# A normalising instruction of VectorE with another operand form, and 32 tokens' products one scan step earlier

## What was changed

The layer norm's instruction takes `rstd` (one value per partition) as a second tensor source that is read again and again with a step of zero, and no longer as a second per-partition scalar; mean and result are as before. The first product of tokens 64 to 95 stands behind scan step 99 and not behind step 100. Step 99 thereby loses its `occupy`, and step 115 gets one in place of its product.

```diff
-FIRST_FROM, SECOND_FROM, THIRD_FROM = 67, 100, 122
+FIRST_FROM, SECOND_FROM, THIRD_FROM = 67, 99, 122
...
                 for b in blocks(s, i):
-                    nc.vector.tensor_scalar(norm_slot(s, i, key)[:, b, :], src[:, b, :], moments[:, n, b, 0:1],
-                                            (rstd_c[:, i % 2] if key == "c" else rstd[:, n])[:, b:b + 1], ALU.subtract,
-                                            ALU.mult).then_inc(normed, 1)
+                    by = (rstd_c[:, i % 2] if key == "c" else rstd[:, n])[:, b:b + 1]
+                    nc.vector.scalar_tensor_tensor(norm_slot(s, i, key)[:, b, :], src[:, b, :], moments[:, n, b, 0:1],
+                                                   by.broadcast_to([P, D]), ALU.subtract, ALU.mult).then_inc(normed, 1)
```

## What the kernel has to compute

```python
def _layer_norm(x, g, b):                      # (L0, L1, L2, L3 alike)
    m = jnp.mean(x, axis=-1, keepdims=True)
    v = jnp.mean((x - m) ** 2, axis=-1, keepdims=True)
    return (x - m) * jax.lax.rsqrt(v + EPS) * g + b
...
xn = _layernorm(x, g2, beta2)
U = (xn @ W_in.T + b_in) @ Bmat
def step(s, u_t):
    s = jax.nn.silu(s @ A.T) + u_t             # 128 tokens, in order
    return (s, s)
_, states = jax.lax.scan(step, jnp.zeros((16, 64)), U.transpose(1, 0, 2))
ssm_out = jnp.einsum('tbs,sh->bth', states, Cmat)
x = residual + ssm_out
...                                            # plus a term from program_probs
```

## The kernel as it stood

| | |
|---|---|
| time, median of 3 runs (lowest to highest) | 802.48 us (801.19 to 804.74) |
| the profiled execution: its time, its span | 803.27 us, 801.4 us |
| busy: TensorE matmul, VectorE, ScalarE, GpSimd | 762.5, 570.5, 437.3, 336.8 us |
| L1155, five forms together, of VectorE's busy time | 79.5 us in 128 instructions |
| the chain that ended last | PE 71%, DVE 14%, of which L1155 2% |
| granted clock of TensorE, whole span | 0.973 |
| granted clock, 764 to 771 us | 1.00 |
| granted clock, 771 to 772, 772 to 774, 780 to 790, 790 to 802 us | 0.56, 0.50, 0.50, 0.50 |
| last matmul of the program ends at | 797.8 us |

### Its profile

One profiled execution on the slowest core, in us unless ns is written; L12 is line 12 of the kernel. 1 busy time (PEld: TensorE's weight loads), 2 busy tenths in 40 slices (PEclk: granted clock), 3 DMA queues, 4 the chain that ended last, 5 costly groups with the idle time before them and its releaser, 6 DMA issues.

```text
span 801.4 us, 17323 instructions
## 1 busy us (share of the span) xinstructions
PE 762.5 (95%) x5964; PEld 608.4 (76%) x5964; DVE 570.5 (71%) x2307; ACT 437.3 (55%) x1771; POOL 336.8 (42%) x356
## 2 busy tenths in 40 slices
PE   7799989999999999998999999999999889899998
PEld 5587878788788878887888788878887667655665
DVE  3868888868968995899579987896788467541121
ACT  2655666476835683577456826784366275442321
POOL 1716454535644564344526563455354543330000
PEclk9999998999999999999999999999999999999975
DMA  9810001000000000000000000000000000002012
GB/s 344 280 54 1 22 1 48 27 0 2 20 15 0 2 21 15 1 2 14 21 1 2 14 15 0 2 2 2 1 2 1 1 1 2 1 8 59 22 34 52
DMA packets 17897, 22.33 MB, mean 28 GB/s; under 512 B 4109, under 2 KB 14482, under 8 KB 17170
## 3 DMA queue, kind: packets, MB, share of 16 engines
q1 hardware_dynamic: 16232, 19.78, 8.0%
q10 hardware_dynamic: 1578, 1.45, 0.6%
HBM read 17.82 MB, written 2.10 MB: 25 GB/s over the span
## 4 chain that ended last, share of the span: by engine, by line
PE 71%; DVE 14%; issue 4%; SPq 4%; POOL 3%; ACT 3%; DMA 0%; DVEq 0%; POOLq 0%
PE work_bank L659 20%; PE work_bank L668 16%; PE work_bank L922 7%; PE scores_bank L831 4%; PE scores_bank L707 3%; PE work_bank L651 3%; PE work_bank L742 3%; PE work_bank L629 3%; DVE probsT L1242 2%; DVE probs L1137 2%; DVE xn L1155 2%; ACT probs L1375 2%; SPq L556 2%; SPq L528 1%; PE work_bank L786 1%
## 5 line engine op out<-in xcount | busy, mean ns | idle before, releaser
L1004 POOL TENSOR_TENSOR probs<-probs,rtotal 128x512 f32<-128x512 f32 (+1 forms) x164 | 165.8, 1024 | 209.7 <-DVE rtotal L1231 209.4
L1375 ACT ACTIVATE probs<-probs,nmx 128x128 f32<-128x128 f32 x512 | 198.0, 390 | 72.7 <-DVE nmx L1137 72.4
L1242 DVE COPY probsT<-work_bank 128x512 f32<-128x512 f32 (+1 forms) x164 | 106.6, 665 | 17.3 <-PE work_bank L922 16.8
L668 PE MATMUL work_bank<-L_w,hidden 128*128 128x256 f32 x512 | 113.6, 380 | 0.0
L668 PEld LDWEIGHTS work_bank<-L_w,hidden 128*128 128x128 f32 x512 | 96.1, 190 | 12.8 <-ACT hidden L1427 0.2
L922 PE MATMUL work_bank<-ident,probs 128*128 128x128 f32 x640 | 92.8, 280 | 5.2 <-POOL probs L1004 3.4
L1375 ACT ACTIVATION_READ_ACCUMULATOR probs<-probs,nmx 128x1 f32 x512 | 96.8, 189 | 0.0
L922 PEld LDWEIGHTS work_bank<-ident,probs 128*128 128x128 f32 x640 | 72.7, 142 | 24.3 <-POOL probs L1004 11.3
L1004 POOL TENSOR_TENSOR rstd<-veps,half 128x2 f32<-128x2 f32 (+1 forms) x59 | 40.7, 689 | 115.3 <-DVE veps L1188 115.1
L1137 DVE CUSTOM_DVE_ANT_0 probs<-scores_bank,bias 128x128 f32<-128x128 f32 x256 | 56.9, 284 | 11.0 <-PE scores_bank L707 10.7
L659 PE MATMUL work_bank<-B_actT,L_w 128*128 128x256 f32 (+1 forms) x288 | 60.7, 359 | 1.0 <-DVE B_actT L1205 1.0
(11 more groups left out here) (196 smaller groups left out, 1487.3 us busy)
## 6 DMA issues: line engine op xcount, KB each, us to landing
L_w<-in_L_w SPq DMA_DIRECT2D x4, 1024.0 KB, 14.8
x_all<-in_x SPq DMA_DIRECT2D x8, 256.0 KB, 4.1
cT<-in_ctxT SPq DMA_DIRECT2D x7, 256.0 KB, 2.6
c_in<-in_ctx SPq DMA_DIRECT2D x7, 256.0 KB, 2.7
rows<-in_rows SPq DMA_DIRECT2D x1, 1280.0 KB, 9.7
out<-x_all SPq DMA_DIRECT2D x8, 128.0 KB
bias<-in_mask SPq DMA_DIRECT2D x7, 128.0 KB, 2.1
L_wk<-in_L_wk SPq DMA_DIRECT2D x3, 256.0 KB, 6.5
```

The source lines that it names most:

```text
L668: mm = nc.tensor.matmul(d[:, b * D:b * D + D], xT, w, start=(n == 0), stop=(n == len(todo) - 1))
L1004: return nc.gpsimd.tensor_tensor(out, a0, a1, op)
L1242: nc.vector.tensor_copy(turn_slot(s, i, key)[:, 0:n], d[:, 0:n * P].rearrange("p (j k) -> p j k", j=n))\
L1375: ins = nc.scalar.activation(e_at[slot][:, j, :], src, ACT.Exp, bias=nmx[:, slot, j:j + 1], scale=1.0 if s == "C" else -1.0, accum_out=tot ...
```

## A guess before measuring

TensorE was taken to bound the kernel where the norms run, TensorE and ScalarE the scan's chain. Clock kept up plus 0.6 us for the wait: 10.9 us less, 791.6 us; norm nothing net. Predicted 791.5 us, range 788 to 802.5.

## Timing with the edit

Run time went down by 1.0%.

Two executions of the changed kernel took 794.87 and 795.74 us, against 801.19 to 805.11 us for the kernel before; the ratio is 0.9899 (95% interval 0.9851 to 0.9948), so 1.0% faster. Two more executions took 846.46 and 846.62 us at a mean granted clock of 0.916 in place of 0.993 to 0.995, and the comparison leaves them out; that happened in 5 of the 15 executions with the new norm instruction in this study and in none with the old one.

The account below looks back on a forecast made before the run.

Parts of the forecast that it names:

- The wait and the clock: Scan, behind step 99: TensorE's 0.56 us idle time goes, and with it the clock's fall from 1.00 to 0.50.
- The size: From 771.54 us to the last matmul: 26.2 us shrink to about 15.9; with 0.6 for the wait, 10.9 us less.
- Products ready in time: Behind step 99: the new product waits for states that VectorE has ready by then, so the idle time goes.
- That the clock would last: Rest of the scan: clock stays 1.00 to the end, as products of tokens 0 to 63 kept it for 18 us.
- The norm, the step that failed: Layer norm on VectorE: new form about 475 ns alone, 65 ns more; gain or loss by GpSimd waiting, nothing counted net.
- the losing case: Norm still waits for GpSimd: 8 us added on VectorE, of which perhaps 1.5 us reach the end.

Follow-up runs that it names:

- the scan's half alone: Kernel before with the first product of tokens 64 to 95 behind step 99 instead of 100, norm instruction unchanged: 791.33 us, 0.983 of the kernel before.
- the four kernels with the old form: Kernel before (805.07 us beside one experiment); with products moved (791.33 us); with the wait behind step 99 removed (792.69 us); with products moved and wait put back (804.09 us).

## Afterwards

### Why the prediction was right, and where a term of it was wrong

The change was forecast to bring 10.9 us by the scan and nothing net by the norm: 791.5 us, faster. It is faster, by 1.0%, and the main cause is the one named: in the scan TensorE no longer stands idle for 0.56 us behind step 99, and so its granted clock no longer falls from 1.00 to 0.50 for the last 26 us. The number that shows it: with that wait alone taken away, every instruction in its old place, the kernel took 0.9837 of the time before.

- **The wait and the clock.** The forecast read the fall of the clock, about 1.3 us behind the idle time, as its consequence. That was an inference from order in time, and the experiments bear it out both ways: without the wait 0.983 and 0.9837 of the time before, whichever product stands behind step 99; with the products moved and the wait put back 0.9985.
- **The size.** 26.2 us at half clock were to shrink by 0.57/0.94, with 0.6 us for the wait: 10.9 us. From the first product of tokens 0 to 63 to the end of the last matmul the kernel before took 47.0 us, the scan's half alone 36.0 us and the whole change 35.9 us (753.1 to 789.0 us). That is 11.0 to 11.1 us.
- **Products ready in time.** The new product behind step 99 was expected to find its states ready. It did: VectorE had them at 770.7 us (addition at 769.73 us, 1.00 us long), and the product began at 771.53 us.
- **That the clock would last.** 18 us at the same pace without a fall were taken as a sign. It stayed at 1.00 from 765 to 789 us.
- **The norm, the step that failed.** Two cases were given, 3 us gained if the new form no longer waits for GpSimd, 1.5 us lost if it does, and nothing was counted net. It does wait: among the norms of `A_cur` the longest takes 1,485 ns where the old form had 1,358 ns, and over all 128 norms the mean is 718 ns in place of 621 ns. The duration without a wait was well foreseen (about 475 ns; the median is 480 ns). The term was mis-sized twice over: one case was set off against the other, and the losing one is worth about 3 us. The norm's new form alone made the kernel 0.44% slower, 3.5 us with an interval of 1.4 to 5.7 us. The idle time of TensorE says the same. In the stretch from the first norm of `B_cur` to the last of `A_cur` (145.8 to 719.4 us before, 145.1 to 721.7 us after) it was idle for 20.2, 20.2, 20.0 and 19.9 us in the profiled executions of the four kernels with the old form, and for 23.3 us in the changed kernel. The length of that stretch is a poorer measure, because short falls of the clock come into it: 573.6, 573.7, 574.9 and 576.2 us with the old form, 576.6 us after. VectorE's 12.4 us more of norms thus reach the end by about a quarter, because TensorE's transposes wait for them: its matmuls waited 8.4 us for a norm after, 5.2 us before. Together with 10.9 us gained, 3 to 3.5 us lost would have given about 795 us; 794.87 and 795.74 us were measured.

Beside the losing case the forecast cited a rule from the Trainium skill ("SBUF — State Buffer", section "SBUF: two separate sides"), by which a VectorE instruction with two SBUF inputs contends with a GpSimd instruction that reads SBUF. The trace agrees: beside two GpSimd products that read SBUF, two of the new norms took 2.36 us, where 480 ns is one's median.

What stays open: why the short idle time suffices to bring the clock down in the scan while longer ones earlier did not (before, TensorE was idle for 3.1 us in all of the stretch from 680 to 700 us, 1.26 us of it in one piece, at a granted clock of 1.00), and why the clock did not come back. Earlier in the same execution it did: behind 1.9 us of idle time between 652 and 654 us it read 0.50 from 656 to 658 us and 1.00 again from 659 us. Nor was it shown how long the wait must be. With the products moved and the wait put back, the clock read 0.50 from 770.2 us on, some 0.2 us after the idle time began and before it ended. It is also open why, with the new norm alone, the clock fell in one profiled execution near 716 us, at the start of the scan; that execution took 846.87 us. What was shown is that the clock falls behind step 99 with the wait there and stays up without it.

### What to carry to other kernels

Before a long stretch of small matmuls, look for a wait of TensorE just ahead of the place where the granted clock falls: half a microsecond of waiting cost 11 us here, and it stood in an instruction that only served to keep the engine busy. Such a filler should wait for the least that its bank needs. And an instruction is not freed from a shared resource by turning a scalar into a stream: first find a row of the trace in which the new kind of operands meets the same neighbour, or try the two halves of a change apart, since here one hid that the other costs about 3 us.

### What the runs showed of the hardware that was not expected

- In two kernels the clock fell from 2.4 to 1.2 GHz at a wait of 0.56 us on TensorE, 1.3 us behind its end in one and while it lasted in the other, and did not come back before the last matmul (26.7 and 29.1 us later), though the engine counts as busy from the end of the wait on. At 1.2 GHz a scan step took 0.94 us, at 2.4 GHz 0.58 us.
- A norm with its reciprocal root as a second tensor source of step zero takes 480 ns in the median, 70 ns more than the form with two per-partition scalars, and is delayed beside GpSimd by up to a microsecond (1,485 ns), as that is (1,358 ns). Of two GpSimd products of 128x512 beside two such norms the first took 1,039 ns and the second 1,221 ns; the longest of the 164 products of this kind took 1,257 ns after and 1,182 ns before.
